# Dispatch MLP: token-major scatter into accumulator banks that already hold the residual

## The diff under test

The residual is transposed by matmuls with the identity into the four accumulator banks, token-major, 64 + 38 partitions (two images) by two image pairs of 256 features in each bank. Two of these four groups stand in the place of fillers after the third norm, two in the place of fillers ahead of `rank_t`; the counts of fillers go from 9, 23 and 7 to 0, 2 + 5 and 6. At the end each pair of images is scattered straight into its bank, with `scatter_t` as the weights (72 rows by 64 or 38 columns) and `y_tok` as the moving operand (256 columns), two pairs behind its transposes. VectorE copies each finished bank to SBUF, and eight DMAs store token rows, the last two from two queues. The output is token-major. The diff, cut to its core:

```diff
-        res = cut(2 * HT * KC, "p (k n) -> p k n", k=KC)
+        cut(2 * HT * KC)
+        res = pick_space.rearrange("p (k n) -> p k n", k=4)
...
+        def out_rows(k, t):
+
+            return io["out"].rearrange("(k p t s) d -> k t s p d", k=4, p=2, t=2)[k, t]
+
+        def res_rows(k, t):
+            return res[64 * t:64 * t + S, k, :].rearrange("s (p d) -> s p d", p=2)
...
-            for hf in range(2):
-                sp.wait_ge(dve_evac, evacuated("res3", hf, KC - 1))
-                for kc in range(KC):
-                    sp.dma_start(io["out"][kc * 128:(kc + 1) * 128, hf * HT:(hf + 1) * HT],
-                                 res[:, kc, hf * HT:(hf + 1) * HT]).then_inc(stored, 16)
-            sp.wait_ge(stored, 16 * 2 * KC)
+            for k in range(4):
+                sp.wait_ge(res_done, k + 1)
+                for t in range(2 if k < 3 else 1):
+                    sp.dma_start(out_rows(k, t), res_rows(k, t)).then_inc(stored, 16)
+            sp.wait_ge(stored, 16 * 8)
...
-                    mm((acc[0][0] if tile is None else tile)[:, :], left, right, start=True, stop=True)
+                    mm((acc[1][1] if tile is None else tile)[:, :], left, right, start=True, stop=True)
...
             norm(3)
-            keep_busy(9)
+
+            def residual(k):
+
+                for p in range(2):
+                    for kc in range(KC):
+                        for t in range(2):
+                            b = 4 * k + 2 * p + t
+                            n = 64 if t == 0 else S
+                            mm(four[k][64 * t:64 * t + n, D * p + 128 * kc:D * p + 128 * kc + 128],
+                               h[:, kc, b * S:b * S + n], ident, start=(p == 0 and kc == 0), stop=True, skip_group_check=True)
+
+            residual(0)
+            residual(1)
...
             p = open_tile("probs_t")
+            keep_busy(2)
             pe.wait_ge(spread_done, 1)
...
-            keep_busy(23)
+            p = open_tile("rank_t")
+            keep_busy(5)
+            residual(2)
+            residual(3)
             pe.wait_ge(rank_done, 1)
-            p = open_tile("rank_t")
...
-            keep_busy(7)
+            first = open_tile("gather", 0)
+            keep_busy(6, first)
...
             pe.wait_ge(dve_evac, evacuated("y", E3 - 1))
-            for b2 in range(8):
+            def tokens(b2):
                 p = open_tile("y_tok", b2)
...
+            def scattered(b2):
+                pe.wait_ge(act_evac, evacuated("y_tok", b2))
+                k, p = b2 // 2, b2 % 2
+                for t in range(2):
+                    b = 2 * b2 + t
+                    n = 64 if t == 0 else S
+                    last = mm(four[k][64 * t:64 * t + n, D * p:D * p + D], scatter_t[0:72, b * S:b * S + n],
+                              y_tok[0:72, b, :], start=False, stop=True, skip_group_check=True)
+                if p:
+                    last.then_inc(res_filled, 1)
+
             pe.wait_ge(act_evac, evacuated("scatter_t", 1))
-            for hf in range(2):
-                pe.wait_ge(act_evac, evacuated("y_tok", 4 * hf + 3))
-                for mc in range(KC):
-                    p = open_tile("res3", hf, mc)
-                    for i in range(HB):
-                        b = HB * hf + i
-                        last = mm(p[:, i * S:(i + 1) * S], y_tok[0:72, b, mc * 128:(mc + 1) * 128],
-                                  scatter_t[0:72, b * S:(b + 1) * S], start=True, stop=True)
-                    last.then_inc(tiles_filled, 1)
+            for b2 in range(8):
+                tokens(b2)
+                if b2 >= 2:
+                    scattered(b2 - 2)
+            for b2 in range(6, 8):
+                scattered(b2)
...
+            act.wait_ge(res_done, 4)
+            act.dma_start(out_rows(3, 1), res_rows(3, 1)).then_inc(stored, 16)
...
-            for hf in range(2):
-                for mc in range(KC):
-                    dve.wait_ge(tiles_filled, filled("res3", hf, mc))
-                    p = bank("res3", hf, mc)
-                    V.tensor_tensor(res[:, mc, hf * HT:(hf + 1) * HT], h[:, mc, hf * HT:(hf + 1) * HT], p[:, 0:HT],
-                                    ALU.add).then_inc(dve_evac, 1)
+            for k in range(4):
+                dve.wait_ge(res_filled, k + 1)
+                V.tensor_copy(res[0:64 + S, k, :], four[k][0:64 + S, :]).then_inc(res_done, 1)
...
-    io["out"] = nc.dram_tensor("out_t", (D, T), F32, kind="ExternalOutput").ap()
+    io["out"] = nc.dram_tensor("out", (T, D), F32, kind="ExternalOutput").ap()
...
-    return r.results[0]["out_t"].reshape(D, B, S).transpose(1, 2, 0)
+    return r.results[0]["out"].reshape(B, S, D)
```

More of the change, by code:

```diff
@@ L210, in psum_order @@
         add("act", "y_tok", b2)
-    for hf in halves:
-        for mc in range(KC):
-            add("dve", "res3", hf, mc)
     return out
@@ L399, in build @@
         ptt = cut(256)
+        pick_space = region_x[:, cut.at:cut.at + 4 * 512]
         pick = cut(B * E3 * CAP)
@@ L501, in build @@
         warm_done = sem("warm_done")
+        res_filled = sem("res_filled")
+        res_done = sem("res_done")
         def filled(*name):
@@ L1113, in _ @@
             for g, (t0, r) in enumerate(GRP):
-                p = open_tile("gather", g)
+                p = open_tile("gather", g) if g else first
                 n = r // S * E3 * CAP
```

## What the kernel has to compute

```python
def _L1_ffn_ref(x, choice_w, w1, w2):
    N_EXPERT_CAPACITY = 2
    B, S, D = x.shape
    E = choice_w.shape[0]
    k = S * N_EXPERT_CAPACITY // E
    probs = jax.nn.softmax(jnp.einsum('bsd,ed->bse', x, choice_w), axis=-1)
    G, I = jax.lax.top_k(jnp.swapaxes(probs, -1, -2), k)
    x_in = jnp.take_along_axis(x[:, None, :, :], I[..., None], axis=2)
    h = jax.nn.silu(jnp.einsum('bekd,edf->bekf', x_in, w1))
    x_mlp = jnp.einsum('bekf,efd->bekd', h, w2)
    b_idx = jnp.arange(B)[:, None, None]
    out = jnp.zeros_like(x).at[b_idx, I].add(G[..., None] * x_mlp)
    return out
...
h = h + _L1_ffn_ref(_layernorm(h, axis=-1), ...)
return h
```

## Where the time went without the edit

| what | before |
|---|---|
| time, median of 3 runs | 457.28 us (456.51 to 460.08) |
| the profiled execution, its own time and its span | 458.14 us, 456.3 us |
| TensorE busy (PE), share of the span | 426.0 us, 93% |
| VectorE busy (DVE) | 284.4 us, 62% |
| ScalarE busy (ACT) | 189.1 us, 41% |
| granted TensorE clock, 384 to 386, 386 to 388, 388 to 396, 396 to 398, 398 to 400 us | 1.00, 0.67, 0.50, 0.77, 1.00 |
| granted TensorE clock, 440 to 448, 448 to 450, 450 to 453.5 us | 1.00, 0.53, 0.50 |
| DMA traffic over the span | 38.97 MB |

### Profiler output for the unedited kernel

One profiled execution on the slowest core, in us unless ns is written; L12 is line 12 of the kernel. 1 busy time (PEld: TensorE's weight loads), 2 busy tenths in 40 slices (PEclk: granted clock), 3 DMA queues, 4 the chain that ended last, 5 costly groups with the idle time before them and its releaser, 6 DMA issues.

```text
span 456.3 us, 8852 instructions
## 1 busy us (share of the span) xinstructions
PE 426.0 (93%) x3512; PEld 368.3 (81%) x3512; DVE 284.4 (62%) x578; ACT 189.1 (41%) x442; POOL 68.5 (15%) x67
## 2 busy tenths in 40 slices
PE   8999999999997988999989989997999879999997
PEld 5668888788886766989979989996966656589997
DVE  0495576666677778657857894995954975541011
ACT  1496766166774277442441244143034134022240
POOL 0243134134354006000020000000000210010000
PEclk9999999999998798999989999999999989699996
DMA  8735010100121004752442643461000000007701
GB/s 298 299 90 196 1 47 1 47 8 18 47 70 47 1 0 152 190 157 72 107 146 62 198 119 102 123 237 46 1 1 1 4 3 1 1 0 224 239 1 55
DMA packets 15401, 38.97 MB, mean 85 GB/s; under 512 B 2744, under 2 KB 4280, under 8 KB 15232
## 3 DMA queue, kind: packets, MB, share of 16 engines
q1 hardware_dynamic: 13776, 37.03, 26.2%
q10 hardware_dynamic: 1584, 1.38, 0.9%
HBM read 37.62 MB, written 0.78 MB: 84 GB/s over the span
## 4 chain that ended last, share of the span: by engine, by line
PE 61%; DVE 17%; issue 8%; ACT 8%; DMA 3%; POOL 2%; ACTq 1%; DVEq 0%
PE ring L690 8%; PE ring L691 7%; PE ring L692 7%; PE ring L1153 3%; PE ring L1142 3%; DVE act_hl L1851 3%; PE acc L690 3%; DMA cst<-in_cst 3%; PE acc L691 3%; PE acc L692 3%; PE ring L745 2%; PE ring L828 2%; PE ring L1172 2%; DVE region_x L1822 2%; PE ring L667 2%
## 5 line engine op out<-in xcount | busy, mean ns | idle before, releaser
L690 PE MATMUL ring<-hn_hi,w_hi 128*128 128x304 f32 x256 | 82.9, 324 | 1.6 <-DVE region_x L1822 1.0
L691 PE MATMUL ring<-hn_lo,w_hi 128*128 128x304 f32 x256 | 77.9, 304 | 0.0
L692 PE MATMUL ring<-hn_hi,w_lo 128*128 128x304 f32 x256 | 77.6, 303 | 0.0
L690 PEld LDWEIGHTS ring<-hn_hi,w_hi 128*128 128x128 f32 x256 | 48.6, 190 | 6.4 <-POOL w_lo L2097 1.9
L690 PE MATMUL acc<-act_hl,w_hi 128*128 128x304 f32 x160 | 50.3, 315 | 3.6 <-DVE act_hl L1851 2.7
L691 PE MATMUL acc<-act_hl,w_hi 128*128 128x304 f32 x160 | 49.4, 308 | 0.0
L692 PE MATMUL acc<-act_hl,w_lo 128*128 128x304 f32 x160 | 49.2, 307 | 0.0
L691 PEld LDWEIGHTS ring<-hn_lo,w_hi 128*128 128x128 f32 x256 | 48.7, 190 | 0.1
L692 PEld LDWEIGHTS ring<-hn_hi,w_lo 128*128 128x128 f32 x256 | 48.7, 190 | 0.0
L2097 POOL TENSOR_TENSOR w_lo<-raw,w_hi 128x1024 fp32r<-128x1024 f32 (+1 forms) x16 | 36.3, 2281 | 61.1 <-ACT w_hi L1244 61.0
L1851 DVE TENSOR_TENSOR act_hl<-region_x 128x1216 fp32r<-128x1216 f32 x32 | 44.8, 1419 | 0.3
(11 more groups left out here) (249 smaller groups left out, 818.8 us busy)
## 6 DMA issues: line engine op xcount, KB each, us to landing
raw<-in_pieces SPq DMA_DIRECT2D x26, 512.0 KB, 3.7
region_x<-onehot_rows SPq DMA_DIRECT2D x56, 152.0 KB, 3.7
region_x<-in_mlp SPq DMA_DIRECT2D x9, 512.0 KB, 4.9
raw<-in_mlp SPq DMA_DIRECT2D x7, 512.0 KB, 4.2
region_x<-in_patches SPq DMA_DIRECT2D x6, 288.0 KB, 5.5
csb<-in_csb SPq DMA_DIRECT2D x1, 1510.5 KB, 13.7
raw<-in_pieces SPq DMA_DIRECT2D x4, 256.0 KB, 3.1
region_x<-in_wlin ACTq DMA_DIRECT2D x6, 128.0 KB, 5.7
```

Source lines behind the costliest of these rows:

```text
L690: mm(out, w[0][cols_w], x[0][cols_x], start=start, stop=False)
L691: mm(out, w[0][cols_w], x[1][cols_x], start=False, stop=False)
L692: return mm(out, w[1][cols_w], x[0][cols_x], start=False, stop=stop)
```

## Forecast, written ahead of the run

The prediction took TensorE alone to bound the kernel's end: 457.3 us, less 3.0 for transposes and scatter, plus 0.2 for the last copy and 0.5 for the residual's matmuls, gave 455.0 us, range 451.8 to 458.0 us.

## On the chip

Slower: a run takes 0.71% more time than it did.

| what | before | after |
|---|---|---|
| median, runs side by side | 459.92 us (15 runs) | 463.25 us (15 runs) |
| ratio after to before, 95% interval | 1 | 1.0071 (1.0039 to 1.0104) |
| the profiled execution's span | 456.3 us | 460.8 us |
| end of experts to the end of VectorE's last operation | 440.0 to 453.6 us | 440.4 to 449.9 us |
| from there to the end of the span | 2.7 us | 10.9 us |

The changed kernel is slower by 0.7%. The ratio compares undisturbed runs only, so it need not equal the quotient of the medians.

A forecast was written before the change was run, and what follows sets the result against it.

The forecast's parts named there:

- the wider last copy: At the kernel's end, the last copy reads 512 columns instead of 304: an estimated 0.2 us more.
- path to a slower kernel: Residual matmuls run at half clock past the ranking, 0.23 us each, and keep the clock low into the gather: 461.5 us.
- The scatter's term: At the kernel's end, the new scatter takes 6.5 us; with the transposes 13.1 us become about 10.1 us, 3.0 us less.
- the estimate of a partial overlap: In the last scatter, two token blocks go to different output partitions, so about 7.6 us one after another become 6.5 us.
- The filler's term: After the third norm and before the rank transposes, the residual's 64 matmul records replacing fillers cost 0.5 us on the whole.

## Looking back

### Why the prediction was wrong

**The forecast was 455.0 us, slightly faster; the kernel became 0.7% slower. The main cause is the store: each of the eight output DMAs now has 38 rows as its slowest dimension and runs on two of the 16 DMA engines.** In the profile after, the DMA share stood at 0.13 to 0.14 from 449 to 459 us, at up to 49 GB/s, and 10.9 us passed from the end of VectorE's last operation to the end of the span (the tail), where it was 2.7 us before. With only the stores recut into 32 and 6 rows the changed kernel's tail fell to 3.1 us, and the ratio to the kernel before went from 1.0071 to 0.991 (0.986 to 0.9961). With only the old kernel's stores cut into pieces of 38, 38, 38 and 14 partitions, its tail grew to 9.6 us and its ratio to 1.0156 (1.0122 to 1.019). The Trainium skill (DMA: Bandwidth & Descriptors, Why a DMA increments its semaphore by 16 and not by 1) says that a transfer takes the largest number of engines, at most 16, that divides the slowest dimension of both its patterns. The traces agree, if each engine sends one small packet for its part of a store: 2 for a store of 38 rows, 16 for one of 128, and 176 in all for eight of 32 and eight of 6.

**The step that failed: the stores, which end the kernel, got no term in the sum.** The prediction said that after the transposes and the scatter "only the last addition and the stores come", put the wider last copy at 0.2 us more (measured 0.69 us against 0.47), and added nothing for the new stores, as if the same 0.62 MB would leave as fast in another shape. The missing term was 8.2 us. The diff shows the shape: an access pattern that begins with `s`, 38 long, where there were 128 partitions. What to compute was bytes over the engines that the shape allows: 622,592 bytes at the 48 GB/s that two engines showed are 13.0 us, more than the 8.6 us of transposes and scatter together, so that issuing the first store at 444.49 us, 5.4 us before the end of the last copy, can't hide it. The miss would have been larger but for the other two terms, scatter with last copy and fillers, which together came out 3.3 us better than forecast. The path to a slower kernel that the prediction did name, half-clock residual matmuls that slow the gather, had a price of 461.5 us; that this lies near the measured time is chance, as it did not happen.

**The scatter's term was right in kind and too small.** It was forecast that 13.1 us of transposes and scatter become 10.1 us; they took 8.6 us. The clock stayed full, as the prediction expected: it was granted at 1.00 up to the last scatter matmul, where in the kernel before it had fallen to 0.50 at about 448 us. That the longer columns kept it there, the reason that the prediction gave, is not shown. In the kernel before, the scatter's records followed each other every 0.11 us at full clock and every 0.21 us at half clock, and about 22 of the 64 came at half clock; so about 2.2 us of the 4.5 us is the clock, an estimate from these figures. Two scatter matmuls into different partition blocks cost 0.12 to 0.15 us for each record (four in 0.58 us, and the last twelve in 1.51 us), not the 0.20 us of the estimate, against 0.23 us for 256-column records with full-width weights. The overlap was complete and not partial: in the trace the records come in pairs, one for each block, which start within 0.02 us of each other, and the pairs follow every 0.21 to 0.25 us, so a pair costs about what one full-width record costs. (The score matmuls of 13 ns on which the estimate of a partial overlap leaned are less alike than it said: they use 32 input rows of 128, and two that follow each other use different ones.) The residual shows that the blocks do it: its first 32 records went from 1.96 to 2.52 us when its matmuls were reordered so that four in a row write the same block, and inside one block four records took 0.65 us, against 0.63 us for four transposes with 72 weight columns and 0.60 us for four with 114. The Trainium skill (TensorEngine Tiling (Array Packing), Key Properties) says that different tiles of the array can load weights and multiply in parallel. The 0.56 us agree with that.

**The filler's term had the wrong sign.** It was forecast that the residual's matmuls, put in the place of fillers, cost 0.5 us: up to 1.3 us of delay ahead of the routing, and no difference ahead of the rank transposes. The first 32 records took 1.96 us where nine fillers had taken 2.11, so the routing was not delayed. The second 32 took 3.62 us mostly at half clock, 0.11 us each there and not the 0.23 us of the prediction's path to a slower kernel. With the five fillers before them they took 5.9 us (393.22 to 399.10 us) where 23 fillers had taken 7.8 us, and ended before VectorE had the ranks. In the kernel before, the rank transposes had waited behind the fillers until 1.4 us after the ranking; that wait is gone, and the stretch from the third norm to the rank transposes became 1.4 us shorter. The clock did not stay low into the gather: it was back at 1.00 from 400 us on.

**What the change is worth without the store's shape.** The two gains are 4.2 us (transposes, scatter and last copy) and 1.4 us (ranking) in the profiles, and with the stores recut into 32 and 6 rows the tail keeps 0.4 us of loss: 5.2 us less by stages. The timed runs of that kernel were faster than the kernel before by 0.4 to 1.4%.

### What to carry to other kernels

When a change re-lays an output, read the new store's slowest dimension before anything else, and cost the transfer by the engines that this number allows, not by its bytes at the old rate. Here it was worth splitting 38 rows into 32 and 6, even though that doubled the number of DMAs. A flat DMA share of two sixteenths, with all compute engines idle, was the sign to look for in a profile. And fillers that stand in front of a wait can themselves be the wait: compare the time at which they end with the time at which what is waited for is done.

### What the runs showed of the hardware

- Two DMA engines stored at up to 49 GB/s together, the same for rows of 1,024 bytes in the changed kernel and of 1,216 bytes in the old kernel's stores in pieces of 38.
- A 128-column fp32 record with 64 or 38 weight columns took about 0.06 us when its output blocks alternated (32 in 1.96 us) and 0.08 us when they changed only after every eight records (32 in 2.52 us); a transpose with 72 weight columns in the kernel before took 0.11 us (32 in 3.69 us), all at a granted clock of 1.00. To one block alone, four records of 64 weight columns took 0.65 us, about as long as four transposes with 72 (0.63 us) or 114 (0.60 us).
- The granted clock held 1.00 through transposes mixed with 256-column scatter matmuls, from 440.49 to 449.13 us, and fell to 0.50 at about 448 us in the kernel before, in the 38-column ones that had started at 443.57 us, though both look fully busy in the records. Why is not shown.
